# Second expert layer: from every expert on every token to rows routed to slots in DRAM

### What is the reference?

```python
def _L1_ffn_ref(x, Wg, bg, W1, b1, W2, b2):          # E = 8 experts, D = 128, H = 512
    xf = x.reshape(-1, D)
    gate_logits = xf @ Wg + bg
    top_w, top_i = jax.lax.top_k(gate_logits, 2)
    top_w = jax.nn.softmax(top_w, axis=-1)
    w_dense = jnp.sum(jax.nn.one_hot(top_i, E, dtype=xf.dtype) * top_w[..., None], axis=1)
    out = jnp.zeros_like(xf)
    for e in range(E):
        h = jax.nn.gelu(xf @ W1[e] + b1[e], approximate=False)
        out = out + w_dense[:, e:e + 1] * (h @ W2[e] + b2[e])
    return out.reshape(B, L, D)
...
    x = x + _L1_gnn_ref(_layernorm(x, axis=-1), ...)
    x = x + _L1_ffn_ref(_layernorm(x, axis=-1), ...)
```

### What was edited?

A pass over the tokens in the second graph stage makes normalised rows with tokens on the partitions, picks each token's two experts and computes a slot for each of the two choices, counted per expert with a capacity of all tokens. GpSimd writes the rows to these slots in DRAM (`slots`, filled with padding rows earlier in the kernel), 128 rows in one indirect transfer. A table says for each of 39 tiles of 512 slots where it starts and whose it is. Each tile is loaded, turned, taken through its expert, turned back, weighted, and scattered to one place per token and choice in `shares_out`. At the end both shares of every token are read back and added to x. The split weights are computed ahead of the first expert layer's additions and kept in DRAM (`wsplit`); each tile loads both of its expert's weights into one of two buffers each. Before, 128 pairs of tile and expert were computed. The core of the diff:

```diff
+TILES1 = (2 * TOK + E1 * (TILE - 1)) // TILE
+CAP = TOK
+SLOT_ROWS = E1 * CAP + (TILES1 - 2 * TOK // TILE) * TILE
+PADS = SLOT_ROWS // (18 * P)
...
+            for n in range(PADS):
+                sp.dma_start(slots[n * 18 * P:(n + 1) * 18 * P, :].rearrange("(p n q) c -> p n (q c)", n=6, q=3),
+                             PAD[:, :, :].rearrange("p q c -> p (q c)").unsqueeze(1).to_broadcast([P, 6, 3 * ROW_F]))\
+                  .then_inc(S["f1", "prefill"], 16)
+
...
+            for e in range(E1):
+                sp.wait_ge(S["f1", "split"], 4 * (e + 1))
+                sp.dma_start(wsplit[0, e], W1T[:, e % 2, :, :].bitcast(F32)).then_inc(S["f1", f"kept{e % 2}"], 16)
+                sp.dma_start(wsplit[1, e], W2T[:, e % 2, :, :].bitcast(F32)).then_inc(S["f1", f"kept{e % 2}"], 16)
...
-            with sp.Fori(0, NT) as t:
-                sp.wait_ge(S["f1", "out"], t + 1)
-                sp.dma_start(outT[:, tok(t)], X[:, tok(t)]).then_inc(stored, 16)
-            sp.wait_ge(stored, 16 * NT)
+            sp.wait_ge(S["f1", "table"], 1)
+            for r in range(2):
+                sp.wait_ge(S["f1", f"kept{r}"], 32 * E1 // 2)
+            sp.wait_ge(S["f1", "side"], 16)
+            sp.wait_ge(S["f1", "sent"], 16 * 2 * TOK // P)
+            def load_rows(k):
+                if k >= 3:
+                    sp.wait_ge(S["f1", "xT"], k - 2)
+                    sp.wait_ge(S["f1", "idx"], k - 2)
+                first = sp.value_load(TAB[0:1, 0, k:k + 1], min_val=0, max_val=SLOT_ROWS - TILE)
+                sp.dma_start(XR[:, k % 3, :, :], slots[bass.ds(first, TILE), :].rearrange("(p q) c -> p q c", q=4))\
+                  .then_inc(S["f1", f"xr{k % 3}"], 16)
+
+            load_rows(0)
+            load_rows(1)
+            for k in range(TILES1):
+                e = sp.value_load(TAB[0:1, 1, k:k + 1], min_val=0, max_val=E1 - 1)
+                if k >= 2:
+                    sp.wait_ge(S["f1", "hid"], C1 * (k - 1))
+                sp.dma_start(W1T[:, k % 2, :, :].bitcast(F32), wsplit[0, bass.ds(e, 1), :, :, :].rearrange("e p a h -> (e p) a h"))\
+                  .then_inc(S["f1", f"w1{k % 2}"], 16)
+                if k >= 4:
+                    sp.wait_ge(S["f1", "yf"], k - 3)
+                    sp.wait_ge(S["f1", "idx"], k - 3)
+                sp.dma_start(BT[:, k % 4, :], bsplit[bass.ds(e, 1), :, :].rearrange("e p k -> (e p) k"))\
+                  .then_inc(S["f1", f"bt{k % 4}"], 16)
+                if k + 2 < TILES1:
+                    load_rows(k + 2)
+                if k >= 2:
+                    sp.wait_ge(S["f1", "used"], C1 * (k - 1))
+                sp.dma_start(W2T[:, k % 2, :, :].bitcast(F32), wsplit[1, bass.ds(e, 1), :, :, :].rearrange("e p a h -> (e p) a h"))\
+                  .then_inc(S["f1", f"w2{k % 2}"], 16)
+
+            def rows_of(array, first):
+                return array[first:first + 2 * TILE, :].rearrange("(b p) d -> p b d", p=P)
+
+            def load_pair(n):
+                for c in range(2):
+                    sp.dma_start(YIN[:, n % 4, c, :].rearrange("p (b d) -> p b d", d=D),
+                                 rows_of(shares_out, c * TOK + n * 2 * TILE)).then_inc(S["f1", f"yin{n % 4}"], 16)
+
+            sp.wait_ge(S["f1", "added0"], 16 * 4 * ((TILES1 + 1) // 2))
+            sp.wait_ge(S["f1", "added1"], 16 * 4 * (TILES1 // 2))
+            for n in range(4):
+                load_pair(n)
+            for n in range(NT // 2):
+                sp.wait_ge(S["f1", "fin"], n + 1)
+                sp.dma_start(rows_of(out, n * 2 * TILE), X[:, bass.ds(n * 2 * TILE, 2 * TILE)].rearrange("p (b d) -> p b d", d=D))\
+                  .then_inc(S["f1", "stored"], 16)
+                if n + 4 < NT // 2:
+                    load_pair(n + 4)
+            sp.wait_ge(S["f1", "stored"], 16 * NT // 2)
...
+            pool.wait_ge(ld_w, 16 * N_LOADS)
+            for e in range(E1):
+                if e >= 2:
+                    pool.wait_ge(S["f1", f"kept{e % 2}"], 32 * (e // 2))
+                for k, w in enumerate((W11[:, e, :], W21[:, e, :, :].rearrange("p c d -> p (c d)"))):
+                    part = (W1T, W2T)[k][:, e % 2, :, :]
+                    g.tensor_copy(part[:, 0, :], w).then_inc(S["f1", "split"], 1)
+                    pool.wait_ge(S["f1", "split"], 4 * e + 2 * k + 1)
+                    g.tensor_tensor(part[:, 1, :], w, part[:, 0, :].bitcast(F32), ALU.subtract)\
+                     .then_inc(S["f1", "split"], 1)
...
-            for k, (w, high, low) in enumerate(((W11[:, :, :], W11H[:, :, :], W11L[:, :, :]),
-                                                (W21[:, :, :, :], W21H[:, :, :, :], W21L[:, :, :, :]))):
-                g.tensor_copy(high, w).then_inc(S["f1", "split"], 1)
-                pool.wait_ge(S["f1", "split"], 2 * k + 1)
-                g.tensor_tensor(low, w, high.bitcast(F32), ALU.subtract).then_inc(S["f1", "split"], 1)
+            pool.wait_ge(S["f1", "prefill"], 16 * PADS)
+            for h in range(NT // GROUP):
+                pool.wait_ge(S["f1", "slots"], h + 1)
+                for u in range(GROUP):
+                    for q in range(TILE // P):
+                        for k in range(2):
+                            j = k * GROUP * 4 + 4 * u + q
+                            g.indirect_dma_start(slots, bass.IndirectOffsetOnAxis(ap=SLOT[:, h, j:j + 1], axis=0),
+                                                 XROW[:, h, u, q, :], None).then_inc(S["f1", "sent"], 16)
+
+            for k in range(TILES1):
+                pool.wait_ge(S["f1", "idx"], k + 1)
+                pool.wait_ge(S["f1", "out"], k + 1)
+                for q in range(4):
+                    g.indirect_dma_start(shares_out, bass.IndirectOffsetOnAxis(ap=SEND[:, k % 3, q:q + 1], axis=0),
+                                         BACK[:, k % 2, q * P:(q + 1) * P], None).then_inc(S["f1", f"added{k % 2}"], 16)
...
+            def low_part(k):
+                dve.wait_ge(S["f1", "xh"], k + 1)
+                v.tensor_tensor(XL[:, k % 2, :], PS[:, 0, :], XH[:, k % 2, :].bitcast(F32), ALU.subtract)\
+                 .then_inc(S["f1", "xl"], 1)
+
+            def shares(k):
+                is_first, gap, weight, place = (WSIDE[:, k % 3, n, :] for n in range(4))
+                dve.wait_ge(S["f1", f"xr{k % 3}"], 16 * (k // 3 + 1))
+                dve.wait_ge(S["f1", f"bt{k % 4}"], 16 * (k // 4 + 1))
+                if k >= 3:
+                    dve.wait_ge(S["f1", f"added{(k - 3) % 2}"], 16 * 4 * ((k - 3) // 2 + 1))
+                small(v.tensor_scalar(is_first, XR[:, k % 3, :, CHOICE], BT[:, k % 4, 5:6], 0.5, ALU.is_equal, ALU.subtract))
+                v.tensor_tensor(gap, is_first, XR[:, k % 3, :, GAP], ALU.mult).then_inc(S["f1", "gs"], 1)
+                small(v.scalar_tensor_tensor(place, is_first, -float(TOK), XR[:, k % 3, :, TOKEN], ALU.mult, ALU.add))
+                v.scalar_tensor_tensor(SEND[:, k % 3, :], place, TOK / 2.0, spare_id[:, k % 2, :], ALU.add, ALU.min)\
+                 .then_inc(S["f1", "idx"], 1)
+
+            def weighted(k):
+                weight = WSIDE[:, k % 3, 2, :]
+                dve.wait_ge(S["f1", "tanh"], k + 1)
+                small(v.tensor_scalar(weight, weight, 0.5, 0.5, ALU.mult, ALU.add))
+                dve.wait_ge(S["f1", "back"], k + 1)
+                if k >= 2:
+                    dve.wait_ge(S["f1", f"added{k % 2}"], 16 * 4 * (k // 2))
+                v.tensor_tensor(blocks(BACK[:, k % 2, :]), blocks(PS[:, 6 + k % 2, :]),
+                                weight.unsqueeze(2).to_broadcast([P, 4, P]), ALU.mult).then_inc(S["f1", "out"], 1)
+
+            def biased(k):
+                dve.wait_ge(S["f1", "used"], C1 * (k + 1))
+                if k >= 2:
+                    dve.wait_ge(S["f1", "back"], k - 1)
+                v.tensor_scalar(YF[:, k % 2, :], PS[:, 4 + k % 2, :], BT[:, k % 4, 4:5], None, ALU.add)\
+                 .then_inc(S["f1", "yf"], 1)
+
+            low_part(0)
+            for j in range(C1 * TILES1 + 6):
+                k, c = j // C1, j % C1
+                if k < TILES1:
+                    dve.wait_ge(S["f1", "act"], j + 1)
+                    if j >= RING:
+                        dve.wait_ge(S["f1", "used"], j - RING + 1)
+                    v.tensor_tensor(HIDL[:, j % RING, :], NX[:, j % RING, :], HIDH[:, j % RING, :].bitcast(F32), ALU.subtract)\
+                     .then_inc(S["f1", "low"], 1)
+                    if c == 1 and k + 1 < TILES1:
+                        low_part(k + 1)
+                    if c == 0:
+                        shares(k)
+                if j >= 6 and (j - 6) % C1 == 0:
+                    biased((j - 6) // C1)
+                if j >= 9 and (j - 9) % C1 == 0:
+                    weighted((j - 9) // C1)
+
+            for n in range(NT // 2):
+                pair = X[:, bass.ds(n * 2 * TILE, 2 * TILE)]
+                dve.wait_ge(S["f1", f"yin{n % 4}"], 32 * (n // 4 + 1))
```

(209 more changed lines are left out.)

363 lines of the change are left out of this document (148 added, 215 removed).

### What did one profiled run look like?

The page is one execution under the profiler, slowest core; times in us unless marked ns, Lnnn a source line. Parts: engine busy times, 40 slices in busy tenths (PEclk is TensorE's granted clock), DMA queues, the critical chain, the costliest instruction groups (busy, mean ns, idle before and its releaser), DMA issues.

```text
span 2106.8 us, 26842 instructions
## 1 busy us (share of the span) xinstructions
PE 1863.6 (88%) x7252; PEld 1253.3 (59%) x7252; DVE 1502.8 (71%) x6313; ACT 1108.9 (53%) x1899; POOL 99.3 (5%) x83
## 2 busy tenths in 40 slices
PE   4777757877778988999999997999999999999999
PEld 3655553334443466333333885787778767877777
DVE  5777778898996445989756444668666866677776
ACT  1112115543344422333332123889887988799998
POOL 3000000000000230000002200000000000000000
PEclk9555558898889988999999997999999999999999
DMA  5000000000000000000000000000000000000000
GB/s 231 1 1 0 1 1 0 1 0 0 0 0 1 0 1 0 1 1 0 0 1 2 0 0 0 6 6 6 7 6 6 6 7 6 6 6 6 6 6 10
DMA packets 6728, 17.94 MB, mean 9 GB/s; under 512 B 2592, under 2 KB 3264, under 8 KB 5568
## 3 DMA queue, kind: packets, MB, share of 16 engines
q1 hardware_dynamic: 6592, 16.42, 2.0%
HBM read 12.16 MB, written 4.19 MB: 8 GB/s over the span
## 4 chain that ended last, share of the span: by engine, by line
PE 76%; DVE 19%; issue 2%; ACT 2%; DMA 1%; SPq 0%; ACTq 0%; DVEq 0%
PE PS L1518 11%; PE PS L1520 11%; PE PS L1519 11%; PE PS L1487 6%; PE PS L1477 5%; PE PS L1417 5%; PE PS L1424 4%; PE PS L1387 3%; PE PS L1307 3%; PE PS L1314 3%; PE PS L1328 3%; PE PS L1479 2%; PE PS L1357 2%; PE PS L1561 1%; PE PS L1456 1%
## 5 line engine op out<-in xcount | busy, mean ns | idle before, releaser
L1117 DVE TENSOR_TENSOR HIDL<-NX,HIDH 128x512 fp32r<-128x512 f32 x512 | 352.8, 691 | 207.4 <-ACT NX L1281 200.1
L1280 ACT ACTIVATE HIDH<-PS,B 128x512 fp32r<-128x512 f32 x512 | 357.1, 698 | 38.1 <-PE PS L1520 27.3
L1281 ACT ACTIVATE NX<-PS,B 128x512 f32<-128x512 f32 x512 | 357.9, 699 | 0.0
L1417 PE MATMUL PS<-Hh,WL 128*128 x504 | 225.4, 599 | 59.3 <-ACT CX L1197 42.0
L1518 PE MATMUL PS<-NXH,W11H 128*128 128x512 f32 x512 | 234.7, 458 | 0.0
L1417 PEld LDWEIGHTS PS<-Hh,WL 128*128 128x128 f32 x504 | 105.7, 213 | 172.7 <-issue 160.9
L1518 PE MATMUL PS<-HIDH,W21H 128*128 128x512 f32 x512 | 202.1, 395 | 2.7 <-DVE HIDL L1117 2.7
L1520 PE MATMUL PS<-NXL,W11H 128*128 128x512 f32 x512 | 203.2, 397 | 0.0
L1519 PE MATMUL PS<-NXH,W11L 128*128 128x512 f32 x512 | 202.2, 395 | 0.0
L1520 PE MATMUL PS<-HIDL,W21H 128*128 128x512 f32 x512 | 200.5, 392 | 0.0
L1519 PE MATMUL PS<-HIDH,W21L 128*128 128x512 f32 x512 | 199.8, 390 | 0.0
(11 more groups left out here) (429 smaller groups left out, 3210.2 us busy)
## 6 DMA issues: line engine op xcount, KB each, us to landing
X<-xT SPq DMA_DIRECT2D x4, 1024.0 KB, 7.9
W<-f1w SPq DMA_DIRECT2D x2, 2048.0 KB, 11.5
outT<-X SPq DMA_DIRECT2D x16, 256.0 KB, 2.0
WL<-wihT SPq DMA_DIRECT2D x1, 1024.0 KB, 13.0
WL<-whhT SPq DMA_DIRECT2D x1, 1024.0 KB, 14.2
W<-f0w SPq DMA_DIRECT2D x2, 512.0 KB, 11.5
WG<-wg SPq DMA_DIRECT2D x1, 128.0 KB, 10.5
BG<-bg SPq DMA_DIRECT2D x2, 64.0 KB, 11.5
```

Source lines behind the costliest of these rows:

```text
L1117: v.tensor_tensor(HIDL[:, k % RING, :], NX[:, k % RING, :], HIDH[:, k % RING, :].bitcast(F32), ALU.subtract).then_inc(S["f1", "low"], 1)
L1280: a(HIDH[:, k % RING, :], PS[:, k % 3, :], ACT.Gelu, bias=B11[:, e, c:c + 1])
L1281: a(NX[:, k % RING, :], PS[:, k % 3, :], ACT.Gelu, bias=B11[:, e, c:c + 1]).then_inc(S["f1", "act"], 1)
L1417: ins = mm(wide(PS[:, 4 * u + k, :], p), WIH[:, p - 1, k, :], window(p, i, u, t), start=True, stop=(t == 0))
```

### What were the times without the change?

| | |
|---|---|
| median of 3 runs | 2108.58 us (2107.78 to 2108.66) |
| profiled execution | 2108.52 us, span 2106.8 us |
| TensorE busy | 1863.6 us (88%) |
| VectorE busy | 1502.8 us (71%) |
| ScalarE busy | 1108.9 us (53%) |
| GpSimd busy | 99.3 us (5%) |
| moved by DMA | 17.94 MB |

### What did the forecast say?

The prediction took ScalarE, transfers and GpSimd as nearly level limits of a unit. Scatters done at 1407 + split 15 + filling 6 + units 281 + end 70 = 1779 us profiled, 1785 us timed, range 1690 to 1900.

### Did it help?

Run time went down by 12.0%.

The kernel after takes 1856.26 us (median of 4 runs, 1854.44 to 1858.4) against 2108.62 us before: the ratio is 0.8803, 95% interval 0.8788 to 0.8818, 252 us less. The forecast was 1785 us. The profiled execution has a span of 1854.0 us.

The account below looks back on a forecast made before the run.

Parts of the forecast that it names:

- The engine that limits a unit: In the expert layer's units, ScalarE sets the length: 6.19 us before, about 6.4 us after, from eight Gelus and a copy.
- a unit's length as the longest of its engines' work: In the routed units, ScalarE, transfers and GpSimd are nearly level; 7.2 us a unit, 281 us for 39 units.
- Transfers: In each routed unit, moving 1.57 MB at the first slice's 231 GB/s costs 6.8 us, nearly level with ScalarE.
- The scatter of the rows ahead of the units: Before the units, 128 row scatters in series on GpSimd, 1.5 us each, start near 1215 and are done near 1407.
- the split of the weights: In the first expert layer, before its additions, 32 GpSimd passes take up to 41 us, partly slack; 15 us taken.
- the 1300 forecast: In the second graph stage, routing replaces the 31 us preparation, so the last group's places are known near 1300.
- Filling the pipeline: At the start of the routed units, filling the pipeline takes 6 us.
- The end: After the units, 8 MB read back and 4 MB stored in 512-byte pieces at under 200 GB/s take about 70 us.
- The way to slower: On GpSimd, indirect transfers over 3 us each make the kernel slower; at 4.5 us, near 2580 us; chance 0.03.

### Why the prediction held in direction and range, and what it missed by 71 us

**Main cause of the measured outcome.** The change makes the kernel 252 us faster because 39 routed units (one tile of rows with one expert each) replace 128 dense ones, and it keeps less than it could since each unit became dearer. Leaving out 64 of the units of the kernel before, with the preparation of their two groups of tiles, took 408.3 us off, 6.38 us a unit; leaving out the last 19 of the 39 after took 194.9 us off, 10.26 us a unit (one run each). By the traces the units went from 801.8 to 402.3 us (-399.5), the first expert product came 106.6 us later, and the end grew by 40.1 us: -252.8 us of span.

**The engine that limits a unit was wrong, and the size near it was luck.** The prediction held that ScalarE sets a unit's length, before with the 6.19 us of eight Gelus and a copy, after with some 6.4 us. The durations after do add up to 8 x 0.684 + 0.598 + 0.20 = 6.27 us. But one Gelu starts 0.57 us after the other and lasts 0.68 us, so such a sum counts time twice: in the last four tiles of the kernel before, units stand 5.72 us apart, under the 6.19. TensorE, whose products the prediction left out of a unit, is the limit by the traces, though no run changed its work alone. Before, it was busy for 770.9 of the 780 us from 1310 to 2090 us, with 97% of the chain of waits on its instructions, and ScalarE for 690.5. After, with one more buffer for the list of places to which a unit's rows go, it was busy for 187.7 of 190 us, with 24 products at 0.23 us and eight transposes a unit, and ScalarE for 161.3.

**The step that failed: a unit's length as the longest of its engines' work, 7.2 us.** It was 9.99 us. The units took 402 us where 281 were forecast, 121 us more: 109 us of it are 39 times the difference in length, 12 us filling and emptying. The prediction asked which engine or transfer had most to do, and never followed a buffer round. The list of places to which a unit's rows go has three buffers. VectorE may fill one for unit k only when the four scatters of unit k-3 have landed, and it works in order, so it also holds back the low parts that TensorE needs next. Those scatters start only when the rows of unit k-3 are weighted, two units after its products began. From there it is 0.75 us to the first scatter, 6.32 us till the fourth has landed, and 2.9 us till the next unit's rows are weighted. VectorE idled 176.1 us at that one wait. With a fourth buffer for the list and nothing else changed the kernel took 1726.06 us, 130 us less, at 6.58 us a unit; that is the cause shown. Against that time the forecast would have been 59 us too high.

**Transfers were a wrong suspect in that step.** The prediction let 1.57 MB a unit cost 6.8 us at the 231 GB/s of the first slice, nearly level with ScalarE. That rate was no ceiling: in the slice the DMA engines were busy for 5 tenths. With 1 MB of weights a unit left out the kernel took 1851.71 us, 4.5 us less, which is within the spread of the runs, at 9.83 us a unit. With the fourth buffer the same bytes ran at 241 GB/s in 6.58 us, and there leaving the weights out brought only 2.4 us more (1723.65 us, one run). The Trainium skill, page Perfetto Trace Analysis, section DMA Instruction — SWDGE (GPSIMD), says that the profile ends such an instruction when its descriptors are made, not when the data has moved. The trace agrees: GpSimd is busy 0.96 us with a transfer, and the wait ends 2.21 us after its start.

**The scatter of the rows ahead of the units was right in kind, and its start by luck.** The prediction had 128 indirect transfers in series on GpSimd, from 1230 us with the delay of the split, done by 1422. They ran from 1234.2 to 1401.8 us. Each took 1.30 us and not the 1.5 taken. The start fits since two misses cancel: the split of the weights delayed it by 2.9 us and not 15, and the first list of slots came 16 us later for the rest. The four lists, at 1233.0, 1273.3, 1312.1 and 1337.2 us, were 40, 39 and 25 us apart where 30 had been taken, and the last came 37 us after the 1300 forecast. That did not matter, as GpSimd was still at the transfers of the lists before and waited for none after the first. With the second choices left out (64 transfers) GpSimd did wait for every list, and the kernel took 1813.72 us, 42.5 us less (one run): the series lies on the path. Filling the pipeline took 7 us (6 forecast). With both, the first product came at 1409 us, 19 us earlier than the 1428 of the forecast.

**The split of the weights was put too high.** The forecast had 15 us of delay in the first expert layer. The 32 passes of GpSimd ran from 828.8 to 862.1 us, and the first addition there moved from 865.22 to 868.07 us, the last from 1147.65 to 1150.51 us: 2.9 us, the rest was slack.

**The end was put too high.** 12 MB in pieces of 512 bytes took 42.7 us and not 70: they ran at 300 GB/s, where under 200 had been taken, a rate that no row had shown.

**The sum.** -19 us at the start of the units, +121 in them, -27 at the end: 75 us from the predicted span of 1779 to the measured 1854. Terms too high at the start and at the end hid part of the one too low, so the total is closer than its parts. The timed run lies 2.3 us above the span where 6 had been added, which leaves the 71 us.

**The way to slower did not come near.** The prediction held that the kernel could end slower only at over 3 us an indirect transfer on GpSimd, and 1.26 to 1.30 us were measured. The Trainium skill, page DMA: Bandwidth & Descriptors, section Anatomy of one DMA — SWDGE (gpsimd) path, gives a fit of 2.0 us plus bytes / 436e3, which for 64 KB is an estimate of 2.15 us for one such transfer. The trace agrees with 2.21 us from start to landing; in series they overlap, and the pitch is what counts.

### What carries over to other kernels?

Price a pipelined loop by its rings and not by its busiest engine alone: for each buffer, add up the time from the write through all readers, a transfer's landing included, and divide by the number of its buffers. In this case a list of places is written at 1487.68 us and its scatters have landed at 1516.81: 29.1 us over three buffers are 9.7 of the 9.9 us of a unit. The durations of an engine's instructions can overlap, so its length is read from their starts and not from the sum of durations. A small list that steers a transfer needs as many buffers as the transfer's data has units in flight, here four of 16 bytes a partition against 130 us. And where an in-order engine fills it, its wait is paid by everything behind it.

### What did the runs show that was not expected?

- TensorE's clock followed the waits. Over the units the mean granted clock was 0.90 of 2.4 GHz in the kernel after (part of them thus at its lower level of 1.2 GHz), where TensorE was busy for 249.41 of 330 us, and 1.00 with the fourth buffer, where it was busy for 187.68 of 190 us. The first product of a chunk took 480 ns on average in the one and 427 ns in the other. How much of the 130 us comes with the clock was not separated; VectorE's wait alone fell by 157 us, more than the kernel gained.
- With units at 6.58 us a scatter sometimes landed late: 6.41 us after its start at 1531.90 us, against 2.2 us as a rule. With the weights' loads left out as well, VectorE idled 0.9 us for landings in place of 19.1 us, while the kernel gained 2.4 us.
- 128 rows of 528 bytes to places anywhere in a 36 MB array cost GpSimd no more than 128 rows of 512 bytes to places in a 9 MB one (median busy time of one 0.958 us in both).
